# The first layer's projection as three single-pass products of split inputs and weights

## The diff under test

From image 3 on the projection of the first layer is three products that add up in one PSUM bank: high input by high weights, high input by low weights, low input by high weights. All four operands are of type fp32r; the rows of `xn_hi` and `xn_lo` behind the 96 channels are set once by VectorE, to 1.0 and 0.0. VectorE writes the high input `xn_hi` with the operation that wrote `xnT`; ScalarE writes the full input `xnT` in f32 with an activation (Identity with scale and bias); GpSimd subtracts the two into `xn_lo`. The weights are split once, by ScalarE and GpSimd, in the start. Images 0 to 2 keep the f32 products. In the loop, GpSimd's two slices of the experts' weights move into the first of an image's two steps. The first layer's buffers are freed ahead of the experts' to make room for the new ones.

```diff
+    xn_hi, xn_lo = s["xn_split"]
+    w_hi, w_lo = (sb("w_qkv0_" + n, [P, 3 * C], F32R) for n in ("hi", "lo"))
...
     def pe_project(pe, b):
...
-            for k in range(PER_IMAGE):
-                last = pe.matmul(image_banks[:, k, 0:3 * C], xnT[:, k * P:(k + 1) * P], w_qkv[:], start=True, stop=True)
+            if isinstance(b, int) and b < SPLIT_FROM:
+                for k in range(PER_IMAGE):
+                    last = pe.matmul(image_banks[:, k, 0:3 * C], xnT[:, k * P:(k + 1) * P], w_qkv[:], start=True,
+                                     stop=True)
+            else:
+                if isinstance(b, int) and b == SPLIT_FROM:
+                    pe.wait_ge(q["wq_lo"], 1)
+                halves = [(image_banks[:, k, 0:3 * C], slice(k * P, (k + 1) * P)) for k in range(PER_IMAGE)]
+                for to, cols in halves:
+                    pe.matmul(to, xn_hi[:, cols], w_hi[:], start=True, stop=False)
+                    pe.matmul(to, xn_hi[:, cols], w_lo[:], start=False, stop=False)
+                at_least(pe, q["xn_low"], b - SPLIT_FROM + 1)
+                for to, cols in halves:
+                    last = pe.matmul(to, xn_lo[:, cols], w_hi[:], start=False, stop=True)
             last.then_inc(q["qkv_ready"], 1)
...
+    def act_full_input(act, b, ready=None):
+        if image(b):
+            if ready is not None:
+                ready(act)
+
+            if isinstance(b, int) and b == SPLIT_FROM:
+                act.wait_ge(q["qkv_ready"], SPLIT_FROM)
+            at_least(act, q["xn_low"], b - SPLIT_FROM)
+            nc.scalar.activation(xnT[0:C, :], s["xT_all"][:, b, :], ACT.Identity, bias=s["gn_shift"][:, bass.ds(b, 1)],
+                                 scale=s["gn_scale"][:, bass.ds(b, 1)]).then_inc(q["xn_full"], 1)
+
+    def act_weights(act):
+
+        nc.scalar.activation(w_hi[:], w_qkv[:], ACT.Copy).then_inc(q["wq_hi"], 1)
...
         if k == 0:
+            if not (isinstance(b, int) and b < 2):
+                act_full_input(act, b + 2)
             act_stacks(act, n + 3, b + 1, 1)
         act_copy_probs(act, n - 1, 1 - k)
...
-            v.tensor_scalar(xnT[0:C, :], s["xT_all"][:, b, :], s["gn_scale"][:, bass.ds(b, 1)],
+            to = xnT if isinstance(b, int) and b < SPLIT_FROM else xn_hi
+            v.tensor_scalar(to[0:C, :], s["xT_all"][:, b, :], s["gn_scale"][:, bass.ds(b, 1)],
                             s["gn_shift"][:, bass.ds(b, 1)], ALU.mult, ALU.add).then_inc(q["xnT_ready"], 1)
...
+    def pool_weights(pool):
+
+        pool.wait_ge(q["wq_hi"], 1)
+        nc.gpsimd.tensor_tensor(w_lo[:], w_qkv[:], w_hi[:], ALU.subtract).then_inc(q["wq_lo"], 1)
+
+    def pool_low_input(pool, b):
+        if image(b):
+
+            at_least(pool, q["xn_full"], b - SPLIT_FROM + 1)
+            at_least(pool, q["xnT_ready"], b + 1)
+            nc.gpsimd.tensor_tensor(xn_lo[0:C, :], xnT[0:C, :], xn_hi[0:C, :], ALU.subtract).then_inc(q["xn_low"], 1)
+
     def pool_step(pool, b, k, third):
+        if k == 0 and not (isinstance(b, int) and b < 1):
+            pool_low_input(pool, b + 2)
         n, to = 2 * b + k + 3, 1 - k
...
     def act_first_image(act, group, ready):
...
         group(act, 1)
+        act_full_input(act, SPLIT_FROM, ready)
         act_stacks(act, 4, 2, 0)
...
             window_steps(pool, a0["pool"], -3, 1)
+            a0["pool_weights"](pool)
             setup["pool_scales"](pool)
...
             def pool_middle(pool, b, k, third):
                 a0["pool"](pool, b, k, third)
-                split_weights(nc, s, q0, 2 * b + k)
+                if k == 0:
+                    split_weights(nc, s, q0, 2 * b)
+                    split_weights(nc, s, q0, 2 * b + 1)
...
             setup["act_bias"](act)
+            a0["act_weights"](act)
-            a0["act_first_image"](act, setup["act_group"])
+            a0["act_first_image"](act, setup["act_group"], setup["group_ready"])
```

More of the change, by code:

```diff
@@ L126, in build, with sb_early @@
         tables_set, bias_split = sem("tables_set"), sem("bias_split")
-        buffers = [attention_buffers(sb, layer) for layer in range(2)]
+        second_buffers = attention_buffers(sb, 1)
+        buffers = [None, second_buffers]
         s = locals()
-        setup = loads_and_tables(nc, sb, sem, a, s)
-        layers = [window_attention(nc, sb, sem, s), row_attention(nc, sb, sem, s)]
+        second = row_attention(nc, sb, sem, s)
+        with ExitStack() as early:
+            def sb_early(name, shape, dt=F32):
+                return early.enter_context(nc.sbuf_tensor(name, shape, dt))
+            buffers[0] = attention_buffers(sb_early, 0)
+            setup = loads_and_tables(nc, sb_early, sem, a, s)
+            s["xn_split"] = [sb_early("xn_" + n, [P, T], F32R) for n in ("hi", "lo")]
+            layers = [window_attention(nc, sb_early, sem, s), second]
         whole_program(nc, s, setup, layers, experts(nc, sb, sem, s, out))
@@ L146 @@
 VALUE_BUFFERS = (3, 2)
+SPLIT_FROM = 3
 FIRST_POOL = 2
@@ L422, in vector_program @@
         v.memset(ones97[:], 1.0)
+        v.memset(s["xn_split"][0][C:P, :].bitcast(F32), 1.0)
+        v.memset(s["xn_split"][1][C:P, :].bitcast(F32), 0.0)
         for layer in range(2):
@@ L556, in weights_ready, with group_ready @@
         pe.wait_ge(weights_loaded, 16 * 2)
+    def group_ready(act):
+        act.wait_ge(s["tables_set"], 2)
     return {"act_images": scalar_images, "act_group": scalar_group, "act_logit": scalar_logit,
@@ L563, in loads_and_tables @@
             "sync": sync_program, "sync_experts": sync_experts, "pool": gpsimd_program, "pool_scales": gpsimd_scales, "act": scalar_program, "pe": tensor_program,
-            "dve": vector_program, "act_bias": scalar_bias, "bias_split": vector_bias_split, "scales": vector_scales,
+            "group_ready": group_ready, "dve": vector_program, "act_bias": scalar_bias, "bias_split": vector_bias_split, "scales": vector_scales,
             "second_attention": vector_second_attention, "second_weights": vector_second_weights, "key_factor_ready": key_factor_ready, "tables_ready": tables_ready, "weights_ready": weights_ready}
@@ L644, in window_attention @@
              "probsT_ready", "probsT_copied_a", "probsT_copied_b", "pv_ready", "rsum_ready", "o_ready", "oT_ready",
-             "oT_copied", "proj_out_ready", "x_ready", "stat_ready", "w1_split", "w2_split")
+             "oT_copied", "proj_out_ready", "x_ready", "stat_ready", "w1_split", "w2_split",
+             "xn_full", "xn_low", "wq_hi", "wq_lo")
     q = {n: sem(n + "0") for n in names}
@@ L988, in act_norm_and_values, with act_first_image @@
         act_values(act, b, b, 1)
-    def act_first_image(act, group):
+    def act_first_image(act, group, ready):
         act_squares(act, 1)
@@ L1021, in dve_first_image @@
         root(v, 1)
-    return {"pe": pe_step, "act": act_step, "dve": dve_step, "pool": pool_step, "q": q, "normalise": dve_normalise,
+    return {"act_weights": act_weights, "pool_weights": pool_weights,
+            "pe": pe_step, "act": act_step, "dve": dve_step, "pool": pool_step, "q": q, "normalise": dve_normalise,
             "sp_stacks": sp_stacks,
```

## The program it belongs to

```python
def _L0_conv_ref(x, qkv_w, qkv_b, proj_w, proj_b, ...):      # x is _gn(x), the group-normed input
    xr = jnp.roll(x, (-s0, -s1), axis=(1, 2))
    xw = ...                                                # windows of 64 tokens, 64 windows in all
    qb = qkv_b.at[C:2 * C].set(0.0)
    qkv = xw @ qkv_w.T + qb                                 # <- this projection: 96 channels to 288
    q, k, v = ...
    attn = normalised q @ normalised k * scale + bias + mask
    out = softmax(attn) @ v
    return out @ proj_w.T + proj_b                          # windows and roll undone
```

## Baseline

| What | Before |
|---|---|
| Time, median of 3 runs | 423.79 us (421.24 to 423.88) |
| The profiled execution's own time | 417.15 us |
| Its span | 415.3 us |
| TensorE (PE) busy | 369.7 us, 89% |
| VectorE (DVE) busy | 302.9 us, 73% |
| ScalarE (ACT) busy | 279.1 us, 67% |
| GpSimd (POOL) busy | 139.3 us, 34% |
| Chain that ended last | PE 66%, DVE 16%, ACT 9%, issue 5%, DMA 3% |
| Records of the projection (L662) | 64, the first at 20.0 us, the last at 132.5 us |

### Profiler output for the unedited kernel

How to read it: one execution, slowest core, us unless ns; L and a number is a source line. 1 busy time by engine, 2 the same in 40 slices (tenths; PEclk the granted TensorE clock), 3 DMA queues, 4 the chain that set the end, 5 groups by cost and what they waited for, 6 DMA issues and landing times.

```text
span 415.3 us, 14640 instructions
## 1 busy us (share of the span) xinstructions
PE 369.7 (89%) x5454; PEld 269.0 (65%) x5454; DVE 302.9 (73%) x748; ACT 279.1 (67%) x647; POOL 139.3 (34%) x327
## 2 busy tenths in 40 slices
PE   2776999999999886989898988999999999999995
PEld 1344666666666565666676766688667777777773
DVE  1786788888888846676666783766796777777775
ACT  1466767676777544777777766577867777777773
POOL 8024243635445233556655542791200000000000
PEclk9998699999999999899999987799999999999998
DMA  7127132221222322363333330230014031130300
GB/s 214 30 47 156 41 61 61 57 57 38 60 55 57 58 42 39 60 78 67 66 76 67 65 59 2 58 98 1 21 56 119 2 95 52 44 95 0 95 19 19
DMA packets 58982, 24.77 MB, mean 60 GB/s; under 512 B 53299, under 2 KB 57801, under 8 KB 58182
## 3 DMA queue, kind: packets, MB, share of 16 engines
q1 hardware_dynamic: 58586, 24.19, 26.4%
q0 software_dynamic: 96, 0.07, 0.2%
q10 hardware_dynamic: 268, 0.08, 0.1%
HBM read 10.06 MB, written 1.68 MB: 28 GB/s over the span
## 4 chain that ended last, share of the span: by engine, by line
PE 66%; DVE 16%; ACT 9%; issue 5%; DMA 3%; ACTq 0%; DVEq 0%
PE score_banks L1829 5%; PE image_banks L1235 5%; PE image_banks L662 5%; PE score_banks L1826 4%; PE score_banks L1827 4%; PE score_banks L721 4%; PE score_banks L1815 3%; PE score_banks L1816 3%; PE score_banks L1817 3%; DVE negmax L852 3%; PE bank L1280 3%; PE bank L739 2%; PE bank L756 2%; ACT vals L1334 2%; PE score_banks L688 2%
## 5 line engine op out<-in xcount | busy, mean ns | idle before, releaser
L1978 DVE TENSOR_TENSOR hidden_lo<-hidden,hidden_hi 128x512 fp32r<-128x512 f32 x96 | 65.6, 685 | 20.5 <-ACT hidden_hi L1882 20.3
L1880 ACT ACTIVATE hidden<-score_banks 128x512 f32<-128x512 f32 x64 | 38.3, 598 | 22.8 <-PE score_banks L1817 18.2
L956 POOL TENSOR_TENSOR stack<-qk,ones 128x192 f16<-128x192 f32 x32 | 16.4, 513 | 73.6 <-DVE qk L893 72.7
L1829 PE MATMUL score_banks<-hidden_lo,w_hi 128*96 128x512 f32 x96 | 39.0, 406 | 1.8 <-DVE hidden_lo L1978 1.6
L1826 PE MATMUL score_banks<-hidden_hi,w_hi 128*96 128x512 f32 x96 | 38.8, 404 | 0.6 <-ACT hidden_hi L1882 0.6
L1827 PE MATMUL score_banks<-hidden_hi,w_lo 128*96 128x512 f32 x96 | 38.3, 399 | 0.0
L1882 ACT ACTIVATE hidden_hi<-score_banks 128x512 fp32r<-128x512 f32 x64 | 37.9, 593 | 0.0
L852 DVE TENSOR_REDUCE negmax<-score_banks 128x12 bf16<-128x768 f32 x32 | 30.4, 950 | 2.1 <-PE score_banks L688 1.3
L808 ACT ACTIVATE probsT<-score_banks 128x384 f32<-128x384 f32 x32 | 15.7, 490 | 24.1 <-PE score_banks L721 24.1
L1880 ACT ACTIVATE hidden<-bank 128x512 f32<-128x512 f32 x32 | 19.1, 598 | 16.3 <-PE bank L1817 14.7
L721 PE MATMUL score_banks<-perm,probs 128*128 128x128 f32 x192 | 29.3, 291 | 0.1
(11 more groups left out here) (214 smaller groups left out, 971.3 us busy)
## 6 DMA issues: line engine op xcount, KB each, us to landing
xT_all<-gate_scratch SPq DMA_DIRECT2D x8, 768.0 KB, 5.2
x_all<-in_x SPq DMA_DIRECT2D x4, 384.0 KB, 7.7
out<-moe_final SPq DMA_DIRECT2D x8, 192.0 KB, 2.0
qkT<-stack SPq DMA_TRANSPOSE x64, 2.8
w<-in_w SPq DMA_DIRECT2D x1, 579.0 KB
w<-in_w SPq DMA_DIRECT2D x1, 576.0 KB, 6.4
w_qkv<-in_w_qkv SPq DMA_DIRECT2D x2, 144.0 KB, 7.1
perm<-in_permutations SPq DMA_DIRECT2D x1, 256.0 KB, 2.9
```

Source lines behind the costliest of these rows:

```text
L1829: last = pe.matmul(y, w2_hi[:, m, :], hidden_lo[m % HBUF][:], start=False, stop=(i == HC - 1))
L1880: nc.scalar.activation(hidden[m % 2][:], h_bank[m % HBUF], ACT.Gelu)
L1978: v.tensor_tensor(hidden_lo[m % HBUF][:], hidden[m % 2][:], hidden_hi[m % HBUF][:], ALU.subtract).then_inc(q["hidden_lo"], 1)
```

## Expected

The prediction took the first layer's chain of waits through TensorE's projection as the bound: 1.4 us saved over 13 images, less 0.5 us in the start, about 0.9 us less, giving 423.0 us, range 418.5 to 428.0.

## Timing with the edit

Change in run time: +1.5%.

The changed kernel takes 423.77 us (median of 10 runs, 418.77 to 427.55), the kernel before 421.02 us (median of 10, 412.87 to 424.17). Some executions of either kernel are slower than the rest, the traced one of the changed kernel among them, so the ratio is taken over the fast ones alone and is not that of the two medians (1.0065). It is 1.0148 with a 95% interval of 1.0079 to 1.0217: the change makes the kernel slower by about 1.5%, some 6 us.

What follows compares the result with a forecast made beforehand.

Steps and rivals of the forecast that it cites:

- the projection lies on the chain: First layer's steady state: the projection's four records hold TensorE 0.99 us per image on the chain, for 13 images from image 3.
- it comes to 423.0 us: Whole kernel: predicted 423.0 us, about 0.9 us less than before, range 418.5 to 428.0.
- six products take less time than four f32 records: First layer's projection on TensorE: six single-pass products take 0.71 us; with no wait this saves 0.28 us per image.
- the last two products would still end earlier than the projection before: First layer's projection: after waiting for the low part they end near 89.07 instead of 89.18 us, leaving 0.11 us per image.
- Two terms of its sum: Projection's end in each image: GpSimd's low part at 0.61 us and TensorE's last two products at 0.24 us.
- ScalarE's write fits into its idle time: ScalarE, each image: the extra write, about 0.37 us, fits into 0.72 us idle before the copy of the probabilities.
- the start costs 0.5 us: Kernel's start: splitting the weights and two fills may cost an estimated 0.5 us.
- The rival that the prediction named: First layer: low part some 0.4 us later, each image 0.3 us longer, kernel about 428 us; slower by over 1% got 0.20.
- The likeliest case: Whole kernel within 1% of before, chance 0.67; the projection gains 0.11 us per image, 1.4 us in all.

## Afterwards

### Why the prediction was wrong

**The main cause.** TensorE waits in every image from image 3 on for the low part of the input (the full input less its high part), which GpSimd writes behind three other operations, and this wait lies in a closed loop: scaling of queries and keys on VectorE, three stack operations and the low part on GpSimd (0.73 us), the last two products, scores, probabilities and values, the next scaling. The period of an image rose from 7.30 to 7.64 us. With the low part and its wait left out and all else kept, it was 7.20 us and the kernel took 0.9982 (0.9939 to 1.0025) of the time before; with the low part written twice, 8.33 us. With ScalarE's full input left out it stayed at 7.63 us. In the mean of two traces of either kernel the first layer takes 6.1 us longer: 3.7 us of it in eleven steady images, 2.5 us in the start.

**That the projection lies on the chain: right.** The prediction took it from the chain of waits, and every later trace bears it out; for that reason the loss came through in full as well. But the loop through it is not the same: before, it ran over the Square, the sums and the largest scores, and the change closed another one, through GpSimd and the scaling.

**That it comes to 423.0 us: near to the measured 423.77, but by luck.** The prediction set out from 423.79 us, the median of three runs of the kernel before, and took off 0.9 us. Over ten runs the kernel before took 421.02 us, and by the ratio of 1.0148 the change added some 6 us.

**That six products take less time than four f32 records: right in its direction.** The prediction reckoned 0.119 us for each, 0.71 us for six, against 0.99; with the low part and its wait left out they came every 0.135 us and took 0.82 us. That is a gain of 0.17 us on TensorE in place of 0.28. Without the wait, 0.10 us of it reached the period.

**That the last two products would still end earlier than the projection before: the step that failed.** The prediction saw the wait, the order and the place. Two terms of its sum were too small. The low part was put at 0.61 us and took 0.73. The last two products were put at 0.24 us, as if in a stream; after the wait they took 0.53 us in the chain, where with the wait left out they took 0.28 us. The low part is the operand that their weight load reads, so the load could not start before it was there. With GpSimd's low part moved ahead of the three stack operations, two images of three had it just as the four high products ended, and the last two still took 0.53 us: a low part that is there when TensorE comes to its product is not early enough.

The projection is counted from the start of the scaling of queries and keys, in the kernel before from this line of its timeline:

```profile
86.22 0.56 DVE L893 TENSOR_TENSOR qk<-image_banks,rnorm 128x384 f32<-128x384 f32 x1 [0.43 <-ACT vals L801]
```

Before the change the projection ended 2.96 us after that start (86.22 to 89.18); it was forecast to end at 2.85 and ended at 3.30 (86.64 to 89.94). The two terms account for 0.12 and 0.29 us of the miss of 0.45, the handing over between the engines for the rest. The rise over before, 0.34 us, is the rise of the period.

The 0.61 us came from a line through two stack operations, 0.36 us for 96 elements and 0.51 us for 192. The longer of them multiplies one tile by a broadcast column, the shorter subtracts two full tiles, so the slope mixed two kinds of work. Slices of the experts' weights, which subtract two full tiles like the low part, take 286 ns for 48 elements and 320 ns for 64, or 2.1 ns per element; from 367 ns at 96 elements that leads to 0.70 us for 256.
**That ScalarE's write fits into its idle time: right for the steady images, though its size was off, and wrong for image 3.** It was put at 0.37 us like a copy of the same shape and took 0.59. In the steady images it cost nothing: with it left out the period was 7.63 us. At image 3 it came late, as the next part shows. The Trainium skill's page "ScalarE: Activation LUTs", section "What ACT_TABLE_LOAD costs", says that each per-partition scale or bias given by pointer adds about 93 ns. By an estimate from it two of them make 0.19 of the 0.22 us by which the write was longer than the copy, and the trace agrees.

**That the start costs 0.5 us: too small, and mainly for another reason.** From image 0 to image 4 the changed kernel took 33.25 and 34.27 us in two traces, the kernel before 31.74 and 30.75: 2.5 us more in the mean. At image 3 the timeline of the changed kernel has both waits:

```profile
39.51 0.60 ACT L816 ACTIVATE xnT<-xT_all,gn_shift,gn_scale 96x256 f32<-96x256 f32 x1 [1.27 <-DVE gn_shift L522]
...
40.77 0.72 POOL L1008 TENSOR_TENSOR xn_lo<-xnT,xn_hi 96x256 fp32r<-96x256 f32 x1
41.54 0.30 PEld L692 LDWEIGHTS image_banks<-w_qkv_hi,xn_lo 128*128 128x128 f32 x2 [1.00 <-POOL xn_lo L1008]
```

ScalarE waits 1.27 us for the second group's shift, and TensorE's weight load 1.00 us for the low part. The traces divide the 2.5 us:

- 1.0 us from the scaling of image 2 to ScalarE's Square of image 3, the first step behind that image's projection: here the low part waits for ScalarE's full input. The stretch took 3.40 us in both traces of the kernel before and 4.25 and 4.58 with the change (the second partly at a clock of 0.50), but 3.50 with ScalarE's full input left out and 3.22 with the low part left out.
- 0.7 us from there to the scaling of image 3, which goes with the clock. This took 4.63 us at a granted clock of 1.00 (one trace of the kernel before, and with the full input or the low part left out) and 5.59 to 5.94 where the clock was at 0.50 for most of it (the other trace of before, and both of the change). Whether the change makes the clock fall there more often is not shown.
- 0.3 us from image 3 to image 4, the longer period.
- 0.5 us from image 0 to image 2. It took 14.99 and 15.39 us with the change and 14.64 and 14.68 before, but between 14.55 and 15.38 in the four runs that keep the fills of the new tiles and the split of the weights and alter the low part or its input. So a cost of the fills and the split, which the prediction put at 0.5 us, is not shown.

**The rival that the prediction named** (a low part that comes 0.4 us later than reckoned, by a slower subtraction or a late input from ScalarE, and costs 0.3 us per image) had the outcome, 0.34 us per image, but only part of the way to it. In the steady images the subtraction was 0.12 us longer and the input from ScalarE was not late; most of the loss came from the two products behind the wait. It got 20%. The likeliest case had a margin of only 0.11 us per image, and the two terms that this margin hung on were not checked against operations of the same kind and state.

### What to carry to other kernels

An engine that is idle for two thirds of the time is no free place for a new operation, if what feeds it and what waits for it lie in the loop that sets the period: then its whole length is added to the period, as the doubled subtraction shows (0.69 us longer for a second one). Follow the new dependency around to its own start, count every piece, and take each duration from an operation with the same kinds of operands and the same state of the engine, a cold start after a wait included. An operand that TensorE loads ahead of a product has to be there before that load; the two products cost 0.53 us instead of 0.28 even where it came just before the product. Splitting the products paid only where TensorE didn't have to wait for the low part: six products then took 0.82 us instead of 0.99.

### What the runs showed of the hardware

- Two products that TensorE starts after a wait take 0.53 us to their end, the same two behind others 0.28 us. After the wait the weight load (0.19 us each) and the first product are recorded from the same time, 89.40 us; without the wait the load starts at 91.47 us, 0.12 us ahead of its product, while the product before still runs. That the exposed load and the filling of the pipeline make the 0.25 us is a reading of these rows.
- Behind the first layer the same code took between 268.9 and 278.1 us in the eight traces of this case, nearly in the order of the granted clock from 240 to 290 us: 268.9 at 0.97, 269.8 and 270.3 at 0.86 and 0.87, 272.9 at 0.83, 274.4 to 278.1 at 0.76. The two levels are 1.0 (2.4 GHz) and 0.5 (1.2 GHz); this stretch lies where the second layer gives way to the experts. Why the clock stays low for longer in one execution than in the next was not tried. A change of some microseconds in one layer is therefore read from that layer's period, and only then from the span.
